# Last attention unit projected before it is normalised, and the second stage's router weights prepared inside attention

## The chip, the cores and the metric

The kernel runs on the 8 cores of one Trainium2 chip. Each core works on one half (512 tokens) of one of the four batch rows; the cores exchange nothing. The metric is the device time of the slowest core in microseconds. Engines are named as in the profile: PE is TensorE, DVE is VectorE, ACT is ScalarE, POOL is GpSimd, SP is SyncE, whose queue issues the DMAs.

## The reference

The program computes a "macaron" layer on x of shape (4, 1024, 128):

```
x = x + 0.5 * ffn(layernorm(x))
x = x + attention(layernorm(x))      # 16 heads of 64, rope, softmax, out_w (1024 x 128)
x = x + 0.5 * ffn(layernorm(x))
```

`ffn` is a mixture of experts. `scores = sigmoid(x @ gate_w.T)` over 64 experts, `sc = scores + gate_bias`, the best 4 of 8 groups, then the best 8 experts; their scores are divided by their sum and multiplied by 2.5. Every expert computes `silu(x @ wg) * (x @ wu) @ wd` with inner width 64, and the results are added with these weights (zero for the experts not chosen). A shared expert of the same shape is added without a weight.

## The kernel before, in words

Three blocks follow each other on every core, with a barrier between them: `ffn_stage` ("ffn1") on all 1024 tokens of the batch row, `attention_stage` ("attn") with keys and values of all 1024 tokens and queries of the core's own 512, and `ffn_stage` again ("ffn2") on those 512. The trace names the tiles of both ffn stages `ffn_...`. Each engine has its own instruction stream, in the order in which the Python code of its block writes it; semaphores tie the streams together.

To keep precision, most products are made of three fp32r products: each operand is split into a rounded part (`_hi`) and the rest (`_lo`), and hi·hi, lo·hi and hi·lo are added up in PSUM. Products on plain fp32 tiles (softmax weights times values, denominators, output projection) are one call in the code and two records in the trace.

**The second ffn stage.** SP first loads `gate_w`, `gate_bias` and `w_shared` (L205 to L207, all on one semaphore `const_in`), then the weights of the 32 pairs of experts (L214, 12 slots), with a small constant, `twice`, behind the second pair (L230). DVE computes the layer norm; PE turns the result over (L494); ACT writes `x_hi` (L314) and DVE `x_lo` (L383). POOL splits the router weights (`gw_hi`, `gw_lo`, L251, L253) and the shared expert (L254, L256) once all three loads are in. Then PE makes the logits, 12 products (L553 to L555), and goes on to the shared expert and 8 pairs (the nine "loose" steps), whose silu and product are kept, while DVE chooses the experts. On ACT the order is: split of the first pair (L307), sigmoid of the logits (L318), then per loose step a silu (L334), a copy (L336) and a split (L307). After the last of them ACT spreads `twice` into `select` (L343), copies the turned routing weights `cw` (L347, L349), DVE finishes `cw` (L474), and PE needs all of it before its next instruction (L528). From there to the end PE has work without a gap.

**Attention.** Eight units of two heads each. The loop runs over steps g; unit U's eight key blocks are steps 8U to 8U+7: `scores(g)`, on ACT the exponential (L906), on PE `values(g)` one step later (L1190). The sums over keys that the softmax divides by are partly formed on DVE (`acc_d`) and POOL (`acc_p`, L825, L828) and finished on PE by `denominators` (L1202), products of a matrix of ones with the sums: every one of 64 partitions then holds the same sum, queries along the free dimension. For units 0 to 6 the reciprocals are taken via DRAM and spread again by DMA (`turn_den`, `store_back`, `spread_back`), and `normalise` (L1038) multiplies. For unit 7 `last_part` does it in four pieces of 128 queries: reciprocal of a 128x128 piece (L1047), multiplication (L1048), then the piece's projection on PE (`output`, L1216) and the addition to x (L1081). `output(0)` to `output(5)` run in PE's gaps during unit 7, `output(6)` and `output(7)` after it.

Of the kernel before, what the change touches and what calls it, by code (L numbers as in the profile page):

```python
# [19 lines left out]
P = 128  # L20
# [27 lines left out]


# [36 lines left out]
def ffn_stage(nc, sem_of, name, x_sb, w_lo, ident, ident_in, dram, cw_dram, tiles, split, load_x, store_x):  # L86
# [6 lines left out]
    group = SEQ // tokens  # L93
    with ExitStack() as ctx:  # L94
# [9 lines left out]
        twice, select = sb("twice", [P, E]), sb("select", [P, 2 * routed, F], F32R)  # L104
        warm = sb("warm", [P, 1])
        gate_w = sb("gate_w", [P, E])
        gate_bias = sb("gate_bias", [P, E])
        gw_hi, gw_lo = sb("gw_hi", [P, E], F32R), sb("gw_lo", [P, E], F32R)
        stat = sb("stat", [P, 3, tiles])
        x_hi, x_lo = sb("x_hi", [P, tokens], F32R), sb("x_lo", [P, tokens], F32R)  # L110
# [4 lines left out]
        sh_raw = sb("sh_raw", [P, W_PAIR])  # L115
        sh_hi, sh_lo = sb("sh_hi", [P, W_PAIR], F32R), sb("sh_lo", [P, W_PAIR], F32R)
# [17 lines left out]
        const_in, twice_in, selected = (sem(n) for n in ("const_in", "twice_in", "selected"))  # L134
        x_in = sem("x_in") if load_x is not None else None
# [4 lines left out]
        shared_split, gw_split = sem("shared_split"), sem("gw_split")  # L140
# [58 lines left out]
        def _(sp):  # L199
# [5 lines left out]
            sp.dma_start(gate_w[:], dram["gate_w"]).then_inc(const_in, 16)  # L205
            sp.dma_start(gate_bias[:], dram["gate_bias"].partition_broadcast(P)).then_inc(const_in, 16)
            sp.dma_start(sh_raw[:], dram["w_shared"]).then_inc(const_in, 16)  # L207
# [18 lines left out]
            for n in range(PAIRS + lead):  # L226
                if n < PAIRS:
                    load_pair(n)
                if n == 1:
                    sp.dma_start(twice[:], dram["twice"]).then_inc(twice_in, 16)  # L230
# [18 lines left out]
        def _(pool):  # L249
            pool.wait_ge(const_in, 48)  # L250
            nc.gpsimd.tensor_copy(gw_hi[:], gate_w[:]).then_inc(gw_split, 1)  # L251
            pool.wait_ge(gw_split, 1)
            nc.gpsimd.tensor_tensor(gw_lo[:], gate_w[:], gw_hi[:].bitcast(F32), ALU.subtract).then_inc(gw_split, 1)  # L253
            nc.gpsimd.tensor_copy(sh_hi[:], sh_raw[:]).then_inc(shared_split, 1)  # L254
            pool.wait_ge(shared_split, 1)
            nc.gpsimd.tensor_tensor(sh_lo[:], sh_raw[:], sh_hi[:].bitcast(F32), ALU.subtract).then_inc(shared_split, 1)  # L256
# [40 lines left out]
        def _(act):  # L297
# [13 lines left out]

            for g in range(subs):
                act.wait_ge(xt_done, g + 1)
                nc.scalar.activation(x_hi[:, cols_of(g)], turn_ps[g][:], ACT.Copy).then_inc(xt_hi, 1)  # L314
# [17 lines left out]
            for k in range(loose):  # L332
# [7 lines left out]
                for n in splits_at(k):  # L340
                    split_high(n)
            act.wait_ge(twice_in, 16)
            nc.scalar.activation(select[:], twice[:, 0:2 * routed].unsqueeze(2).broadcast_to([P, 2 * routed, F]),  # L343
                                 ACT.Copy).then_inc(selected, 1)
# [24 lines left out]
        def _(dve):  # L369
# [17 lines left out]
            dve.wait_ge(const_in, 48)  # L387
# [103 lines left out]
        def _(pe):  # L491
# [13 lines left out]
            def gate(k):  # L505
                n, s, b = pair_of(k), block_of(k), k % 2
                if n == SHARED:
                    pe.wait_ge(shared_split, 2)
# [39 lines left out]
            pe.wait_ge(gw_split, 2)  # L548
# [62 lines left out]
RECIPS = QT  # L611
# [5 lines left out]

OUT_FROM, EARLY_OUT = KB * (UNITS - 1), UNITS - 2
# [5 lines left out]
def attention_stage(nc, sem_of, name, x_sb, ident, dram, rden_dram):  # L624

    with ExitStack() as ctx:
# [16 lines left out]
        x_hi, x_lo = sb("x_hi", [P, SEQ], F32R), sb("x_lo", [P, SEQ], F32R)  # L643
# [22 lines left out]
        den, den_col = sb("den", [P, BANK]), sb("den_col", [P, 2, BANK // P])  # L666

# [4 lines left out]
        const_in, wv_in = sem("const_in"), sem("wv_in")  # L672
        w_in = [sem("w_in0"), sem("w_in1")]
# [76 lines left out]
        def _(sp):  # L750
# [42 lines left out]

            for g in range(FIRST, LAST):
                if unit_at(g, LOAD_AT) is not None and unit_at(g, LOAD_AT) >= 2:
# [11 lines left out]
        def _(pool):  # L807
# [33 lines left out]
            for g in range(FIRST, LAST):  # L841
# [6 lines left out]
                if unit_at(g, SPLIT_LOW_AT) is not None and unit_at(g, SPLIT_LOW_AT) >= 2:  # L848
                    split_low(unit_at(g, SPLIT_LOW_AT))

        @block.scalar
        def _(act):
# [75 lines left out]
            for g in range(FIRST, LAST):  # L928
# [15 lines left out]
                if unit_at(g, SPLIT_HIGH_AT) is not None and unit_at(g, SPLIT_HIGH_AT) >= 2:  # L944
                    split_high(unit_at(g, SPLIT_HIGH_AT))

        @block.vector
        def _(dve):
# [91 lines left out]
            def last_part(n):  # L1040

                U, cols = UNITS - 1, slice(n * BANK // RECIPS, (n + 1) * BANK // RECIPS)
                if n == 0:
                    dve.wait_ge(den_done, UNITS)
                    dve.wait_ge(norm_done, UNITS - 1)
                    dve.wait_ge(o_copied, UNITS)
                seq(nc.vector.reciprocal(rden[:, cols], misc[:, cols]))  # L1047
                nc.vector.tensor_tensor(o_t[:, U, cols], oc[:, U % 2, cols], rden[:, cols], ALU.mult).then_inc(norm_done, 1)  # L1048
# [27 lines left out]
            for n in range(RECIPS):  # L1076
                last_part(n)
            dve.wait_ge(bias_done, 1)
            for n in range(TILES_OWN):
                dve.wait_ge(outp_done, n + 1)  # L1080
                nc.vector.tensor_tensor(x_sb[:, n, :], out_ps[n][:, 0:P], x_sb[:, n, :], ALU.add)  # L1081

        @block.tensor
        def _(pe):
# [109 lines left out]
            def denominators(U):  # L1194
                take_misc(den_copied, U + 1)
                last_unit = U == UNITS - 1
                pe.wait_ge(sum_pool, PER_POOL * U + len(pool_sums(U)))
                pe.wait_ge(sum_dve, PER_DVE * U + 1 + len(dve_sums(U)))
                terms = [acc_p, acc_d[:, U % 2, :, :]] + ([slot(U, KB - 1)] if last_unit else [])
                for n, term in enumerate(terms):  # L1200
# [131 lines left out]
```

## Time and profile before

| | us |
|---|---|
| median of 3 runs | 528.04 (526.82 to 528.38) |
| the profiled execution | 527.88 |
| its slowest core, first to last instruction | 526.1 |
| its other cores | 521.2 to 525.9 |
| PE, DVE, ACT, POOL busy on the slowest core | 467.4, 367.3, 286.8, 264.1 |

The profiled execution is 1.8 us longer than the span of its slowest core; all positions below are microseconds from the start of a core's span. On core 0 attention's last addition to x ends at 426.2, and the second ffn stage begins at 426.5. In a timeline row "x4" means four instructions merged into one row, and the bracket gives how long the engine had been idle and what ended that. PEclk is the granted clock of TensorE as a share of 2.4 GHz: 1.00 is 2.4 GHz, 0.50 is 1.2 GHz.

### The profile page before, as it was taken

What the parts mean: (1) busy time and instruction counts of PE and PEld (TensorE: products, weight loads), DVE (VectorE), ACT (ScalarE), POOL (GpSimd) and SP (SyncE); (2) the same over time, 40 slices, a digit from 0 to 9 for tenths busy, and PEclk for the clock granted to TensorE, in tenths of its full rate; (3) what the DMA queues carried; (4) which work ended last, traced back from release to release, by engine and by line L of the source; (5) the groups of instructions that cost most, each with busy time, mean ns of one, the idle gap of its engine ahead of it and who ended that gap; (6) DMA issues with size and microseconds to landing.
All of it is one profiled execution on the core that took longest, in us unless ns stands there. A gap on an engine that the chain in (4) does not pass through costs nothing. (4 is left out here: it accounts for less than half of the span.)

```text
span 526.1 us, 7104 instructions; the slowest of 8 cores (521.2 to 526.1 us)
## 1 busy us (share of the span) xinstructions
PE 467.4 (89%) x2191; PEld 303.1 (58%) x2191; DVE 367.3 (70%) x616; ACT 286.8 (55%) x467; POOL 264.1 (50%) x193
## 2 busy tenths in 40 slices
PE   1979999999999378699999999999999928799995
PEld 1857788888886265344444444444445416588883
DVE  4587987777776638879788878787851364378663
ACT  3684666666654434255555655555443225867772
POOL 1348766666664311338475656656371201456653
PEclk9997999999999669589999999999999965999998
DMA  6208356765440621220212212111010017097610
GB/s 170 63 15 196 108 151 182 170 166 154 128 110 1 182 55 40 50 51 20 52 44 49 56 35 61 31 51 41 22 22 0 22 29 219 10 208 241 162 47 21
DMA packets 31077, 45.17 MB, mean 86 GB/s; under 512 B 9344, under 2 KB 20608, under 8 KB 30912
## 3 DMA queue, kind: packets, MB, share of 16 engines
q1 hardware_dynamic: 31040, 44.72, 33.1%
q8 instruction: 18, 0.29, 0.3%
q14 instruction: 19, 0.16, 0.1%
HBM read 37.70 MB, written 0.68 MB: 73 GB/s over the span
## 5 line engine op out<-in xcount | busy, mean ns | idle before, releaser
L274 POOL TENSOR_TENSOR ffn_h_lo<-ffn_h,ffn_h_hi 128x512 fp32r<-128x512 f32 x62 | 80.1, 1293 | 63.1 <-ACT ffn_h_hi L330 63.1
L906 ACT ACTIVATE attn_p<-attn_st 128x1024 f32<-128x1024 f32 x64 | 65.5, 1023 | 56.6 <-PE attn_st L1180 55.1
L1006 DVE TENSOR_REDUCE attn_mx<-attn_max 128x2 f32<-128x1024 f32 x60 | 73.1, 1219 | 32.7 <-PE attn_max L1148 32.7
L498 PE MATMUL ffn_bank<-ffn_x_hi,ffn_w_hi 128*128 128x512 f32 x192 | 77.6, 404 | 0.0
L499 PE MATMUL ffn_bank<-ffn_x_hi,w_lo 128*128 128x512 f32 x192 | 77.5, 403 | 0.0
L500 PE MATMUL ffn_bank<-ffn_x_lo,ffn_w_hi 128*128 128x512 f32 x192 | 76.3, 397 | 0.0
L415 DVE TENSOR_TENSOR ffn_sgc<-ffn_bank,ffn_cw_wide 128x512 f32<-128x512 f32 x72 | 49.7, 690 | 32.6 <-ACT ffn_bank L357 32.0
L330 ACT ACTIVATE ffn_h_hi<-ffn_h 128x512 fp32r<-128x512 f32 x96 | 60.0, 625 | 17.1 <-DVE ffn_h L418 11.9
L357 ACT ACTIVATE ffn_bank<-ffn_bank 128x512 f32<-128x512 f32 x72 | 41.9, 582 | 50.0 <-PE ffn_bank L500 49.8
L1190 PE MATMUL attn_o_ps<-attn_p,attn_vp 128*64 128x512 f32 x256 | 69.0, 618 | 0.1
L828 POOL TENSOR_TENSOR attn_acc_p<-attn_acc_p,attn_p 128x1024 f32<-128x1024 f32 x22 | 58.3, 2649 | 11.1 <-ACT attn_p L906 10.7
L418 DVE TENSOR_TENSOR ffn_h<-ffn_sgc,ffn_bank 128x512 f32<-128x512 f32 x80 | 55.0, 687 | 2.9 <-PE ffn_bank L500 0.2
L817 POOL TENSOR_TENSOR attn_t<-attn_t,attn_rope 128x512 f32<-128x512 f32 x24 | 35.0, 1458 | 38.4 <-DMA attn_t<-attn_t 38.3
L261 POOL TENSOR_TENSOR w_lo<-ffn_raw,ffn_w_hi 128x384 fp32r<-128x384 f32 x32 | 33.7, 1059 | 18.6 <-ACT ffn_w_hi L307 18.6
L500 PEld LDWEIGHTS ffn_bank<-ffn_x_lo,ffn_w_hi 128*128 128x128 f32 x192 | 37.4, 195 | 8.9
L498 PEld LDWEIGHTS ffn_bank<-ffn_x_hi,ffn_w_hi 128*128 128x128 f32 x192 | 37.0, 193 | 8.8 <-issue 0.2
L499 PEld LDWEIGHTS ffn_bank<-ffn_x_hi,w_lo 128*128 128x128 f32 x192 | 37.0, 193 | 8.3
L498 PE MATMUL ffn_bank<-ffn_h_hi,ffn_w_hi 128*128 128x512 f32 x96 | 38.4, 400 | 3.1 <-POOL ffn_h_lo L274 3.1
L825 POOL TENSOR_TENSOR attn_acc_p<-attn_p 128x1024 f32<-128x1024 f32 x8 | 19.0, 2381 | 40.5 <-PE attn_misc L1202 38.6
L499 PE MATMUL ffn_bank<-ffn_h_hi,w_lo 128*128 128x512 f32 x96 | 38.0, 396 | 0.0
L500 PE MATMUL ffn_bank<-ffn_h_lo,ffn_w_hi 128*128 128x512 f32 x96 | 37.5, 391 | 0.0
L1172 PEld LDWEIGHTS attn_st<-attn_q_hi,attn_k_hi 64*128 64x128 f32 x128 | 12.1, 186 | 43.9 <-issue 23.4
(193 smaller groups left out, 859.4 us busy)
## 6 DMA issues: line engine op xcount, KB each, us to landing
ffn_cw_wide<-routing SPq DMA_DIRECT2D x72, 256.0 KB, 4.1
ffn_raw<-in_w_pairs SPq DMA_DIRECT2D x64, 192.0 KB, 6.9
attn_t<-attn_t SPq DMA_DIRECT2D x96, 64.0 KB, 2.0
attn_rden<-softmax_sums SPq DMA_DIRECT2D x14, 128.0 KB, 3.3
attn_w_raw<-in_w_kq SPq DMA_DIRECT2D x8, 128.0 KB, 2.6
attn_rope<-in_rope SPq DMA_DIRECT2D x1, 1024.0 KB, 7.1
x_sb<-in_x SPq DMA_DIRECT2D x2, 256.0 KB, 3.6
attn_p<-in_w_v SPq DMA_DIRECT2D x1, 512.0 KB, 4.7
```

The lines of the kernel that those rows point to most:

```text
L274: nc.gpsimd.tensor_tensor(h_lo[:, i % H_RING, :], h[:, i % H_RING, :], h_hi[:, i % H_RING, :].bitcast(F32), ALU.subtract).then_inc(lo_done, 1)
L330: nc.scalar.activation(h_hi[:, i % H_RING, :], src, ACT.Copy).then_inc(hi_done, 1)
L357: nc.scalar.activation(dst, gate_ps[k % 2][:], ACT.Silu).then_inc(silu_done, 1)
L415: nc.vector.tensor_tensor(sgc[:, b, :], silu, factor, ALU.mult).then_inc(t_done, 1)
L418: nc.vector.tensor_tensor(h[:, i % H_RING, :], sgc[:, b, :], up_ps[b][:], ALU.mult).then_inc(h_done, 1)
L498: nc.tensor.matmul(out, hi, mov_hi, start=first, stop=False, **kw)
L499: nc.tensor.matmul(out, lo, mov_hi, start=False, stop=False, **kw)
L500: return nc.tensor.matmul(out, hi, mov_lo, start=False, stop=last, **kw)
L828: nc.gpsimd.tensor_tensor(acc_p[:], acc_p[:], slot(U, kb), ALU.add).then_inc(sum_pool, 1)
L906: nc.scalar.activation(p[:, g % RING, :, :], st[:], ACT.Exp, scale=HD ** -0.5).then_inc(exp_done, 1)
L1006: nc.vector.tensor_reduce(mx[:, qt, :, kh], max_out(U, n)[:], AX.X, ALU.max).then_inc(max_read, 1)
L1190: last = nc.tensor.matmul(o_ps[i * HD:(i + 1) * HD, :], vp[:, kb, at:at + HD], p[:, g % RING, i, :], start=(kb == 0), stop=(kb == KB - 1))
```

## The change

Two parts, in the attention stage and at the start of ffn2.

1. *Tail of attention.* Unit 7 is projected without having been divided. Its denominators are computed with queries on partitions: the sums (128 keys-partial rows x 128 queries) are the stationary operand and one column of ones is the moving one, so that each query's sum stands on its own partition, eight columns in all (4 query tiles x 2 heads). The three terms are no longer together: the one from POOL comes ahead of the last step, the one from DVE ahead of the last `values`, the one from the last exponential after `output(6)`. The projection of unit 7 is made per head (64 rows each), into eight 128x128 pieces of the two score banks; DVE takes one 128x8 reciprocal, and adds each piece to x multiplied by its query's reciprocal (`add_last`). x gets units 0 to 6 before that in four additions (`add_output`).
2. *Constants of ffn2.* `gate_bias` and `twice` now live in a tile of both stages, `consts`, and are loaded in ffn1 alone. `gate_w` and `w_shared` are loaded again during attention, into the freed `w_raw`, at step 47, and split at step 53 (ACT one copy of 128x448, POOL one subtraction) into the part of `xr` in which attention's `x_hi` stood. In ffn2 their loads, POOL's four operations and the waits on them are gone, and `select` is built right after ACT's second table load, ahead of `x_hi`.

```
-            for n in range(RECIPS):
-                last_part(n)
             dve.wait_ge(bias_done, 1)
-            for n in range(TILES_OWN):
-                dve.wait_ge(outp_done, n + 1)
-                nc.vector.tensor_tensor(x_sb[:, n, :], out_ps[n][:, 0:P], x_sb[:, n, :], ALU.add)
+            for n in range(QT):
+                add_output(n)
+            dve.wait_ge(den_done, UNITS)
+            seq(nc.vector.reciprocal(last_rden[:], misc[:, 0:2 * QT]))
+            for i in range(2):
+                for n in range(QT):
+                    add_last(n, i)
...
+            def add_last(n, i):
+                dve.wait_ge(outp_done, QT + 1)
+                dve.wait_ge(dve_seq, n_seq[0] - (QT - 1))
+                n_seq[0] += 1
+                nc.vector.scalar_tensor_tensor(x_sb[:, n, :], last_cols(n, i), last_rden[:, 2 * n + i:2 * n + i + 1],
+                                               x_sb[:, n, :], ALU.mult, ALU.add).then_inc(dve_seq, 1)
...
+            def last_denominators(n):
+                U = UNITS - 1
+                if n == 0:
+                    pe.wait_ge(den_copied, U)
+                    pe.wait_ge(sum_pool, PER_POOL * U + len(pool_sums(U)))
+                if n == 1:
+                    pe.wait_ge(sum_dve, PER_DVE * U + 1 + len(dve_sums(U)))
+                term = (acc_p, acc_d[:, U % 2, :, :], slot(U, KB - 1))[n]
+                for c in range(QT):
+                    for i in range(2):
+                        last = nc.tensor.matmul(misc[:, 2 * c + i:2 * c + i + 1], term[:, i, c * P:(c + 1) * P], ones[:, 0:1],
+                                                start=(n + c + i == 0), stop=(n == 2), skip_group_check=True)
...
+            def last_output():
+                U = UNITS - 1
+                pe.wait_ge(o_copied, UNITS)
+                for n in range(QT):
+                    for i in range(2):
+                        last = nc.tensor.matmul(last_cols(n, i), oc[MINE[i], U % 2, n * P:(n + 1) * P],
+                                                wo[MINE[i], U, :], start=True, stop=True)
...
+            def load_next_stage():
+                sp.wait_ge(w_split, UNITS)
+                sp.dma_start(pre_raw[:, 0:E], dram["gate_w"]).then_inc(pre_in, 16)
+                sp.dma_start(pre_raw[:, E:PRE], dram["w_shared"]).then_inc(pre_in, 16)
...
+                if g == PRE_SPLIT_AT:      # step 53, in the ACT loop; POOL's loop subtracts at the same step
+                    act.wait_ge(pre_in, 32)
+                    act.wait_ge(proj_done, ITEMS * UNITS)
+                    nc.scalar.activation(x_hi[:, PRE_HI], pre_raw, ACT.Copy).then_inc(pre_hi, 1)
...
+            if not first_stage:
+                build_select()
```

What stands on PE from the last step but one of attention to the second ffn stage, before. `attn_o_ps` is `values`, `attn_misc` the denominators, `attn_max`, `attn_proj` and `attn_turned` are the four outputs of `output`:

```order
L1190 MATMUL attn_o_ps<-attn_p,attn_vp 64x512 x4
L1202 MATMUL attn_misc<-attn_acc_p,attn_ones 64x512 x2
L1202 MATMUL attn_misc<-attn_acc_d,attn_ones 64x512 x2
L1202 MATMUL attn_misc<-attn_p,attn_ones 64x512 x2
L1216 MATMUL attn_max<-attn_wo,attn_o_t 128x128 x2
L1216 MATMUL attn_proj<-attn_wo,attn_o_t 128x128
L1216 MATMUL attn_turned<-attn_wo,attn_o_t 128x128
L1216 MATMUL attn_max<-attn_wo,attn_o_t 128x128 x2
L1216 MATMUL attn_proj<-attn_wo,attn_o_t 128x128
L1216 MATMUL attn_turned<-attn_wo,attn_o_t 128x128
```

And now:

```order
L1232 MATMUL attn_o_ps<-attn_p,attn_vp 64x512 x2
L1257 MATMUL attn_misc<-attn_ones,attn_acc_p 128x1 x8
L1257 MATMUL attn_misc<-attn_ones,attn_acc_d 128x1 x8
L1232 MATMUL attn_o_ps<-attn_p,attn_vp 64x512 x2
L1279 MATMUL attn_max<-attn_wo,attn_o_t 128x128 x2
L1279 MATMUL attn_proj<-attn_wo,attn_o_t 128x128
L1279 MATMUL attn_turned<-attn_wo,attn_o_t 128x128
L1257 MATMUL attn_misc<-attn_ones,attn_p 128x1 x8
L1268 MATMUL attn_st<-attn_wo,attn_oc 128x128 x8
```

Sixteen one-column products now stand between the last two `values`, eight more and eight 128x128 ones behind `output(6)`; six products of 512 columns and four of 128x128 are gone.

SP's queue from attention's last swaps to the loads of ffn2, now (`attn_w_raw` takes the two new loads, `attn_rden` is a unit's reciprocals, spread back):

```order
L806 DMA softmax_sums<-attn_den_col 128x2x4
L818 DMA attn_w_raw<-in_gate_w 128x64
L819 DMA attn_w_raw<-in_w_shared 128x384
L813 DMA attn_rden<-softmax_sums 64x512 x2
L801 DMA attn_den_col<-attn_den 128x1x4 x2
...
L205 UNCONDITIONAL_BRANCH
L221 DMA ffn_raw<-in_w_pairs 128x384 x15
```

The two loads stand between the store and the spreading of unit 4's reciprocals; in ffn2 the pairs are now the first thing in the queue, where four loads of constants stood ahead of or among them.

ACT at the start of ffn2, now:

```order
L318 ACTIVATE ffn_warm<-ffn_stat 128x1
L321 ACTIVATE ffn_select<-consts 128x1536
L328 ACTIVATE ffn_x_hi<-ffn_bank 128x512
L315 ACTIVATE ffn_w_hi<-ffn_raw 128x384
L332 ACTIVATE ffn_scores<-ffn_bank 128x256
```

`ffn_select` stood between the last `ffn_w_hi` of the loose steps and `ffn_cw` before; now it stands behind the warm-up and ahead of `x_hi`.

## Rows read from the trace of the kernel before

**Rows 1.** The cores: span and mean granted clock.

```profile
core 0: 526.1 us, clock 0.936
...
core 7: 525.9 us, clock 0.936
```

**Rows 2.** The chain that ended last, core 0: start, us, what.

```profile
427.34 8.56 DMA ffn_sh_raw<-in_w_shared
...
437.06 0.21 PE ffn_bank L554
...
455.64 1.37 ACT ffn_select L343
...
458.28 1.09 PE ffn_bank L528 x2
```

**Rows 3.** Timeline, core 0, start of ffn2: start, us, instruction, [idle before <-releaser].

```profile
427.81 0.91 SPq L214 DMA_DIRECT2D ffn_raw<-in_w_pairs  x2
...
429.55 0.20 ACT L310 ACTIVATE ffn_warm<-ffn_stat 128x1 f32<-128x1 f32 x1
...
431.66 0.60 ACT L314 ACTIVATE ffn_x_hi<-ffn_bank 128x512 fp32r<-128x512 f32 x1 [1.91 <-PE ffn_bank L494]
432.29 0.69 DVE L383 TENSOR_TENSOR ffn_x_lo<-ffn_bank,ffn_x_hi 128x512 fp32r<-128x512 f32 x1 [1.90 <-ACT ffn_x_hi L314]
436.43 0.52 ACT L307 ACTIVATE ffn_w_hi<-ffn_raw 128x384 fp32r<-128x384 f32 x1 [4.17 <-DMA ffn_raw<-in_w_pairs]
...
436.64 0.42 PE L553 MATMUL ffn_bank<-ffn_gw_hi,ffn_x_hi 128*128 128x64 f32 x1 [5.01 <-POOL ffn_gw_lo L253]
...
439.45 0.38 ACT L318 ACTIVATE ffn_scores<-ffn_bank 128x256 f32<-128x256 f32 x1 [2.49 <-PE ffn_bank L555]
```

**Rows 4.** Timelines of core 2 and of core 7, the first logit product.

```profile
431.29 0.39 PE L553 MATMUL ffn_bank<-ffn_gw_hi,ffn_x_hi 128*128 128x64 f32 x1 [1.50 <-DVE ffn_x_lo L383]
...
436.51 0.42 PE L553 MATMUL ffn_bank<-ffn_gw_hi,ffn_x_hi 128*128 128x64 f32 x1 [3.89 <-POOL ffn_gw_lo L253]
```

**Rows 5.** Windows, core 0 twice, then core 7: from:to, us, busy, PEclk, DMA.

```profile
444.00:446.00 2.00, 2.00 (x8) 1.60 (x7) 1.83 (x13) 1.34 (x4) 0.00 (x0) 0.80 0.64 197
...
461.00:462.00 1.00, 1.00 (x4) 0.79 (x3) 0.93 (x2) 1.00 (x3) 0.00 (x0) 0.57 0.21 23
...
442.00:444.00 2.00, 2.00 (x9) 1.60 (x9) 1.73 (x16) 1.97 (x5) 0.00 (x0) 0.99 0.54 200
```

**Rows 6.** Timeline, core 0, end of attention.

```profile
415.27 2.27 PE L1190 MATMUL attn_o_ps<-attn_p,attn_vp 128*64 128x512 f32 x8
415.38 1.02 ACT L906 ACTIVATE attn_p<-attn_st 128x1024 f32<-128x1024 f32 x1 [1.29 <-PE attn_st L1180]
...
416.94 0.14 PEld L1202 LDWEIGHTS attn_misc<-attn_acc_p,attn_ones 128*64 128x64 f32 x2 [0.28 <-issue]
...
420.04 0.71 PE L1216 MATMUL attn_max<-attn_wo,attn_o_t 128*128 128x128 f32 x4
420.16 0.96 DVE L1047 RECIPROCAL attn_rden<-attn_misc 128x128 f32<-128x128 f32 x1 [2.91 <-PE attn_misc L1202]
...
424.94 0.48 DVE L1081 TENSOR_TENSOR x_sb<-attn_max,x_sb 128x128 f32<-128x128 f32 x2
...
425.91 0.29 DVE L1081 TENSOR_TENSOR x_sb<-attn_turned,x_sb 128x128 f32<-128x128 f32 x1 [0.29 <-PE attn_turned L1216]
```

**Rows 7.** Weight loads and their shapes, core 0: ns minimum/median/maximum, first and last.

```profile
L1202 PEld LDWEIGHTS attn_misc<-attn_acc_p,attn_ones x32: 137/137/137, 256.8 to 417.4; 128*64 128x64 f32 x32
...
L1216 PEld LDWEIGHTS attn_max<-attn_wo,attn_o_t x32: 186/190/192, 391.9 to 422.8; 128*128 128x128 f32 x32
```

**Rows 8.** Timeline, core 0, steps 53 and 54 and POOL's sums of unit 6.

```profile
384.56 1.02 ACT L906 ACTIVATE attn_p<-attn_st 128x1024 f32<-128x1024 f32 x1 [1.35 <-PE attn_st L1180]
...
386.93 1.02 ACT L906 ACTIVATE attn_p<-attn_st 128x1024 f32<-128x1024 f32 x1 [1.34 <-PE attn_st L1180]
...
388.03 5.68 POOL L828 TENSOR_TENSOR attn_acc_p<-attn_acc_p,attn_p 128x1024 f32<-128x1024 f32 x2 [1.96 <-ACT attn_p L906]
```

More of the change, by code:

```diff
@@ L93, in ffn_stage @@
     group = SEQ // tokens
+    first_stage = load_x is not None
     with ExitStack() as ctx:
@@ L102, in ffn_stage @@
         gate_ps, up_ps, cwb_ps, y_ps = [bank[0], bank[3]], [bank[1], bank[4]], [bank[2], bank[5]], [bank[6], bank[7]]
[L104 removed]
+        select = sb("select", [P, 2 * routed, F], F32R)
         warm = sb("warm", [P, 1])
[L106 to L108 removed]
+        gate_bias, twice = consts[:, 0, :], consts[:, 1, :]
+        if first_stage:
+            x_hi, x_lo = xr[:, 0, :], xr[:, 1, :]
+            gate_w, sh_raw = sb("gate_w", [P, E]), sb("sh_raw", [P, W_PAIR])
+            gw_hi, gw_lo = sb("gw_hi", [P, E], F32R), sb("gw_lo", [P, E], F32R)
+            sh_hi, sh_lo = sb("sh_hi", [P, W_PAIR], F32R), sb("sh_lo", [P, W_PAIR], F32R)
+        else:
+            x_hi, x_lo = sb("x_hi", [P, tokens], F32R), sb("x_lo", [P, tokens], F32R)
+            (gw_hi, sh_hi), (gw_lo, sh_lo) = ((half[:, 0:E], half[:, E:]) for half in (xr[:, 0, PRE_HI], xr[:, 0, PRE_LO]))
         stat = sb("stat", [P, 3, tiles])
[L110 removed]
         cw, cw_t = sb("cw", [P, tokens], F32R), sb("cw_t", [E, tokens])
@@ L228, in _ @@
                     load_pair(n)
-                if n == 1:
+                if n == 1 and first_stage:
                     sp.dma_start(twice[:], dram["twice"]).then_inc(twice_in, 16)
@@ L310, in _, with build_select @@
             nc.scalar.activation(warm[:], stat[:, 0, 0:1], ACT.Sigmoid)
+            def build_select():
+                nc.scalar.activation(select[:], twice[:, 0:2 * routed].unsqueeze(2).broadcast_to([P, 2 * routed, F]),
+                                     ACT.Copy).then_inc(selected, 1)
+            if not first_stage:
+                build_select()
             for g in range(subs):
@@ L341, in _ @@
                     split_high(n)
-            act.wait_ge(twice_in, 16)
-            nc.scalar.activation(select[:], twice[:, 0:2 * routed].unsqueeze(2).broadcast_to([P, 2 * routed, F]),
-                                 ACT.Copy).then_inc(selected, 1)
+            if first_stage:
+                act.wait_ge(twice_in, 16)
+                build_select()
             for g in range(subs):
@@ L641, in attention_stage @@
         v_ps = [st[:, 0, :], st[:, 1, :], o_ps[:]]
-        x_hi, x_lo = sb("x_hi", [P, SEQ], F32R), sb("x_lo", [P, SEQ], F32R)
+        x_hi, x_lo = xr[:, 0, :], xr[:, 1, :]
         o_t = sb("o_t", [P, UNITS, OWN])
@@ L1239, in _ @@
                     value_bias()
-                if g == KB * UNITS:
-                    denominators(UNITS - 1)
-            for u in range(EARLY_OUT, UNITS):
-                output(u)
+            output(UNITS - 2)
+            last_denominators(2)
+            last_output()
 def macaron(nc, dram, x, out):
```

94 lines of the change are left out of this document (54 added, 40 removed).

## The prediction, made before the changed kernel was run

> **What bounds the kernel now.** I read the list of cores first: the time is the slowest core's, core 0 with 526.1 us and core 7 with 525.9 [rows 1], and the profiled execution is 527.88, 1.78 more than the span. Then the chain of waits on core 0. The reader is to see in it one DMA of 8.56 us, the load of the shared expert, and near the end of the loose steps one ACT instruction, `select`, 1.37 us, on which PE's L528 hangs [rows 2]. Then the timeline around the seam of attention and ffn2. There PE's first logit product starts at 436.64, although `x_lo`, its last operand, is done at 432.29 + 0.69 = 432.98; it waits for POOL's split of the router weights, and that for the DMA [rows 3]. Last, the end of attention: from the last exponential (ends 415.38 + 1.02 = 416.40) PE does `values`, three denominator terms from 416.94 to 420.04, and `output(6)`; then DVE alternates four reciprocals and four products, and the last addition ends at 425.91 + 0.29 = 426.20 [rows 6].
>
> **Part 2a, the constants of ffn2.** Core 2 shows what PE does when the constants are there in time: it is idle 1.50 us between the transposes and the first logit product, and `x_lo` ends that. Core 0 is idle 5.01 and core 7 3.89, both ended by POOL [rows 3, 4]. So the change takes 5.01 - 1.50 = 3.51 us off core 0 and 3.89 - 1.50 = 2.39 off core 7, and nothing off core 2. It is the slowest two that gain; the slowest core will be another draw than today's.
>
> What is late next? ACT's split of the first pair stands ahead of the sigmoid, and on core 0 its load landed only at 436.43, issued at 427.81, some 8.6 us later [rows 3]. Now it is the first thing issued in the stage, which begins at 426.5, 1.3 us earlier: with the same 8.6 us it lands at 435.1. PE's 12 logit products, 0.21 each [rows 2], then run from 433.1 (0.15 behind `x_lo`) to 435.7, so the sigmoid is not held. The second pair is needed some 3 us after that. I cost it at nothing; if the landing were as late as today, the sigmoid would lose 436.43 + 0.52 - 435.7 = 1.2 us.
>
> **Part 2b, `select`.** It leaves the chain: -1.37 us on every core [rows 2]. It now stands after the warm-up, which ends at 429.75, and would end at 431.15 to 431.25; `x_hi` starts at 431.66 [rows 3]. It is hidden by 0.4 us. If that cover goes, at most its 1.4 us return, ahead of `x_hi` instead.
>
> **Part 2c, what the new work in attention costs.** SP issues two loads at step 47, where it waits for unit 4's store anyway. The ACT copy (128x448; the 128x384 split takes 0.52, so 0.6) falls between two exponentials, 384.56 + 1.02 = 385.58 and 386.93: 1.35 us free [rows 8]. POOL's subtraction (an estimated 1.2 us) waits for it and ends near 387.4; then come unit 6's three other sums. The two at 388.03 take 2.84 each, so the first ends near 390.2. The exponential that overwrites its slot is step 56, three steps of 2.37 us behind 384.56, at 391.7 or later. So it costs nothing. The bound on the other side is half a step, 1.2 us.
>
> **Part 2d, the clock.** From the first logit product PE runs at half rate (PEclk 0.50) until 444.8 on core 0 (0.80 over two us is 0.8 us at half) and, by the same reading, 442.04 on core 7 [rows 5]: 8.2 and 5.5 us after their first products [rows 3, 4], costing half of that. The later start moves with it, so the stretch itself stays; which core draws the long one changes. After the 3.25 us gap before L528 (it ends at 458.28 [rows 2]) core 0's clock falls again until 461.86 [rows 5]: 3.4 to 3.6 us of full work at half rate, 1.7 us lost. The gap shrinks by 1.37 to 1.9 us. Whether the clock then falls no trace of before shows; ends are 0 and -1.7, and I take -1.0, since a gap of half the length will on some cores still do it.
>
> **Part 1, the tail.** The question is what a one-column product costs. Before, a term is 2 products of 512 moving columns, (420.04 - 416.94) / 3 = 1.03 us [rows 6]. Now it is 8 products, 16 records, each loading 128 stationary columns. The nearest rows are the logit products: 128 stationary and only 64 moving columns, one each 0.21 us at half clock [rows 2], so 0.107 at the full one. Two bounds: the load of 64 columns lasts 137 ns, that of 128 lasts 190 [rows 7]; 0.053 more for 64 columns says that 128 need 0.107 again, and if only the difference counted, a record costs 0.053. If a load did not overlap its product, a record costs at least 0.19. I take 0.107, the row of the nearest shape: a term is 16 x 0.107 = 1.71 us, 0.7 dearer than before. The low end is 0.85, the high end 3.04.
>
> The Trainium skill ("TensorE: Matmul & The Clock Gate", Back-to-back issue gap) says that a stream of load and matmul pairs with 128 columns sustains about 81 ns a pair. By that page a term would be an estimated 1.30. The trace shows 107 in the nearest rows and does not agree.
>
> The sum on PE, core 0: `values(62)` starts at 415.27 and takes 1.03 (the shape of a term), to 416.30; two terms, to 419.7; `values(63)`, to 420.75 (before it started at 416.40: the two early terms are not in a gap, PE has only 0.1 us there); `output(6)`, 8 records at the same 0.107, to 421.6; last term, to 423.35; `last_output`, 16 records on 64 rows. They cost between 0.85 (if the two heads' halves run beside each other, each in its half of the array) and 1.71; I take 1.3: 424.65, and 0.12 until DVE starts, as at 420.04 and 420.16 [rows 6]. DVE's four additions, the oc copy and the 128x8 reciprocal (0.2) lie beside PE's work. The eight `add_last` follow at 0.20 each (two additions take 0.48, one 0.28 [rows 6]): 8 x 0.20 + 0.08 = 1.7, end 426.5. Before: 426.20. So the tail gains nothing: +0.3. The 4.8 us of reciprocals and products on DVE (420.16 to 424.94) leave the chain, and 3 x 0.7 of PE work, `last_output` and four more additions take their place. With the ends: 426.5 - 3 x 0.86 - 0.45 = 423.5 (-2.7) and, with 0.19 a record, 3 x 1.33 + 1.74 more, 432.2 (+6.0).
>
> **The sum.** Core 0: 526.1 - 3.5 - 1.4 - 1.0 + 0.3 = 520.5. Core 7: 525.9 - 2.4 - 1.4 - 1.0 + 0.3 = 521.4. To the slowest of eight I add 0.8: core 7 had the short stretch at half clock after its start, 5.5 against 8.2 us, and with core 0's it loses 1.35 more; I take a bit over half. Span 522.2, time 522.2 + 1.8 = 524.0. The profiled execution (527.88) is 0.16 below the median of 528.04, so the forecast is 524.0 in median too, 0.8% faster. A measurement of this kernel tells changes over 0.3% (1.6 us) from none: faster is below 526.5, slower above 529.6.
>
> **Rivals.**
> *Cheap one-column products.* If a record costs 0.053, the tail gains 2.7 instead of losing 0.3: 521.0. For it: the moving work is all but nil. Against: the logit products, whose moving part is also small, show 0.107. With 0.08 a record it is about 522.7.
> *Another wait takes the place.* The first pair's load, with eight cores all issuing 15 loads at the stage's first instant, lands as late as today (+1.2), or the DMA and POOL work in attention costs one step (+1.2), or the clock falls before L528 all the same (+0.7): 525.2 to 526.5. For it: 8.6 us landing on core 0 is long and core 2 did not have it, so it comes of sharing. Against: 1.4 us less queue ahead, and the covers above.
> *The other side: loads of stationary columns that are not overlapped.* Place: PE from 416.3 to the end of `last_output`, 64 records, and DVE waits for all of them. At 0.19 a record, the duration of one load, the tail is 5.7 us longer than forecast: 529.7, slower. It decides from (528.04 - 524.0) / 64 = 0.06 above my 0.107 on: at 0.17 a record all gain of part 2 is spent. Against: four records of `output(6)` take 0.71 with their products [rows 6], less than four loads of 0.19 [rows 7] one after another, so they overlap there.
> *The change doesn't do what it says:* PE is not released earlier in ffn2 since `x_lo` is late. Core 2 rules that out, all but by chance.
>
> **How the numbers follow.** Forecast 0.68, between 522.7 and 525.4. Cheap products, 520.8 to 522.7: 0.15. Another wait, 525.2 to 526.9: 0.11. Unoverlapped loads: 0.04; the rest 0.02. The range of 8 in 10 is 521.2 to 526.8. Faster by over 0.3%: 0.68 + 0.15 and half or more of the third, 0.89. Within 0.3%: 0.07. Slower: 0.04.
>
> **What would show it.** In the changed trace: the first logit product on every core is released by `x_lo` after 1.5 us of idle PE; ACT's `ffn_w_hi` ahead of the sigmoid does not wait for its DMA; `select` ends before `x_hi` starts; the gap before L528 is near 1.9 us, with PEclk telling the rest. In the tail, `attn_misc` takes about 1.7 us a term, the last `values` starts near 3.4 us after the last exponential's end instead of at once, and the last addition ends within a microsecond of 10.0 us after it. A tail over 12 us, or a first logit product that waits for a DMA or for ACT, would make the forecast wrong.

## The result: slower by 0.4%, and the profile after

The changed kernel takes 529.89 us in the median against 527.99 for the kernel before (14 executions of each, run side by side): a ratio of 1.004, 95% interval 1.0028 to 1.0053. The forecast was 524.0, 0.8% faster, with a range that ended at 526.8. It was wrong, and on the wrong side. (In some executions of any of these kernels the cores of one die or both show a lower granted clock and the time is some per cent longer; one of each fourteen here is such a one, and every ratio, and every median in the experiments, leaves them out.)

The profiled execution took 531.6 us. Its slowest core is core 1; core 7 is the fastest [rows 1 show before]:

```profile
core 1: 529.8 us, clock 0.929
...
core 7: 520.5 us, clock 0.943
```

To see where the time went I cut each core's span at four marks: the end of the last exponential of attention, the first DVE instruction of ffn2 (L67), the first logit product, and the first product with `select` (L528 before, L544 after). Means over the eight cores, in us, with the kernels of the experiments below in the same table:

| | tail: last exponential to ffn2 | ffn2 to first logit product | logit product to `select` product | from there to the end |
|---|---|---|---|---|
| before | 9.87 | 7.87 | 21.01 | 68.50 |
| changed | 14.43 | 6.53 | 20.06 | 68.16 |
| part2 | 9.99 | 6.54 | 19.95 | 67.93 |
| part1 | 13.58 | 7.63 | 21.23 | 68.24 |
| wide | 11.18 | 6.53 | 19.70 | 67.80 |
| turned | 7.74 | 6.53 | 19.40 | 67.44 |
| halves | 7.72 | 6.53 | 19.72 | 67.85 |
| late_select | 9.95 | 6.53 | 21.57 | 67.70 |
| again | 14.63 | 6.53 | 19.84 | 67.80 |

So part 2 did what it was meant to (columns 2 and 3: -1.34 and -0.95), and the tail took it all and more: +4.56 where I had +0.3. Here is the tail on core 0, as a timeline of the changed kernel (start, us, engine, line, instruction, [idle before <-releaser]); it answers to [rows 6]:

```profile
414.99 1.02 ACT L938 ACTIVATE attn_p<-attn_st 128x1024 f32<-128x1024 f32 x1 [1.29 <-PE attn_st L1222]
...
415.89 1.95 PE L1257 MATMUL attn_misc<-attn_ones,attn_acc_p 128*128 128x1 f32 x16
...
417.70 2.35 PE L1257 MATMUL attn_misc<-attn_ones,attn_acc_d 128*128 128x1 f32 x16
...
419.98 1.97 PE L1232 MATMUL attn_o_ps<-attn_p,attn_vp 128*64 128x512 f32 x4
...
421.88 1.22 PE L1279 MATMUL attn_max<-attn_wo,attn_o_t 128*128 128x128 f32 x4
...
423.75 3.41 PE L1257 MATMUL attn_misc<-attn_ones,attn_p 128*128 128x1 f32 x16
...
427.09 2.08 PE L1268 MATMUL attn_st<-attn_wo,attn_oc 64*128 64x128 f32 x16
...
429.29 2.16 DVE L1087 SCALAR_TENSOR_TENSOR x_sb<-attn_st,attn_last_rden,x_sb 128x128 f32<-128x128 f32 x8 [1.88 <-PE attn_st L1268]
...
431.77 0.87 DVE L67 BATCH_NORM_STATS2 ffn_scores<-x_sb 128x6 f32<-128x128 f32 x4 [0.32 <-PEq L643]
```

The same kind of term, 16 one-column records, takes 1.81 us at first (415.89 to 417.70) and 3.41 at the end. `values`, 1.08 elsewhere, takes 1.97. Nothing waits; PE is busy without a gap. What changed is its clock, as the windows of core 0 show (from:to, us, busy time of PE, PEld, DVE, ACT and POOL with counts, PEclk, DMA share, GB/s):

```profile
416.00:418.00 2.00, 2.00 (x19) 2.00 (x19) 0.69 (x1) 0.01 (x1) 0.00 (x0) 1.00 0.00 1
418.00:420.00 2.00, 2.00 (x17) 1.99 (x16) 0.00 (x0) 0.00 (x0) 0.00 (x0) 0.76 0.00 0
420.00:422.00 2.00, 2.00 (x6) 0.39 (x5) 0.00 (x0) 0.00 (x0) 0.00 (x0) 0.50 0.00 0
...
424.00:426.00 2.00, 2.00 (x11) 2.00 (x11) 0.29 (x1) 0.00 (x0) 0.00 (x0) 0.50 0.00 0
```

The granted clock falls from 1.00 to 0.50 near 419.0, in the second one-column term, in a stretch in which PE is busy for all of every window. Core 5 of the same execution is the comparison: it runs at half only from 418.3 to 421.7, so its last term and the projection are at full clock:

```profile
416.40 1.93 PE L1257 MATMUL attn_misc<-attn_ones,attn_acc_d 128*128 128x1 f32 x16
...
421.87 1.84 PE L1257 MATMUL attn_misc<-attn_ones,attn_p 128*128 128x1 f32 x16
...
423.64 1.16 PE L1268 MATMUL attn_st<-attn_wo,attn_oc 64*128 64x128 f32 x16
...
424.92 2.16 DVE L1087 SCALAR_TENSOR_TENSOR x_sb<-attn_st,attn_last_rden,x_sb 128x128 f32<-128x128 f32 x8 [0.96 <-PE attn_st L1268]
...
427.40 0.87 DVE L67 BATCH_NORM_STATS2 ffn_scores<-x_sb 128x6 f32<-128x128 f32 x4 [0.32 <-PEq L643]
```

Its tail, and core 7's, is 12.68 us. The other six, which stay at half from their first fall to beyond the tail, have 14.4 to 16.1.

The start of ffn2 on core 0 is as forecast ([rows 3] before):

```profile
434.92 1.47 ACT L321 ACTIVATE ffn_select<-consts 128x1536 fp32r<-128x1536 f32 x1
...
436.93 0.60 ACT L328 ACTIVATE ffn_x_hi<-ffn_bank 128x512 fp32r<-128x512 f32 x1 [0.55 <-PE ffn_bank L509]
...
437.42 0.51 ACT L315 ACTIVATE ffn_w_hi<-ffn_raw 128x384 fp32r<-128x384 f32 x1
...
438.31 0.42 PE L570 MATMUL ffn_bank<-xr,ffn_x_hi 128*128 128x64 f32 x1 [1.41 <-DVE ffn_x_lo L397]
```

### The profile page after: what moved, and what is told of

Read it like the earlier page. It is cut to its first block and busy times, and to the rows that moved or that the text cites. A ratio compares the mean times of both kernels' runs of the same rounds, so it can differ in the third digit from the quotient of the medians.

```text
span 529.8 us, 7194 instructions; the slowest of 8 cores (520.5 to 529.8 us)
## 1 busy us (share of the span) xinstructions
PE 474.3 (90%) x2235; PEld 311.5 (59%) x2235; DVE 365.0 (69%) x617; ACT 287.5 (54%) x468; POOL 264.9 (50%) x190
## 5 line engine op out<-in xcount | busy, mean ns | idle before, releaser
L846 POOL TENSOR_TENSOR attn_t<-attn_t,attn_rope 128x512 f32<-128x512 f32 x24 | 36.5, 1523 | 35.8 <-DMA attn_t<-attn_t 35.6
L514 PE MATMUL ffn_bank<-xr,w_lo 128*128 128x512 f32 x128 | 51.3, 401 | 0.0
L513 PE MATMUL ffn_bank<-xr,ffn_w_hi 128*128 128x512 f32 x128 | 51.0, 398 | 0.0
L276 POOL TENSOR_TENSOR ffn_kept_sg<-ffn_kept_sg,ffn_kept_up 128x512 f32<-128x512 f32 x19 | 26.6, 1414 | 48.7 <-DVE ffn_wsum L476 48.7
L515 PE MATMUL ffn_bank<-xr,ffn_w_hi 128*128 128x512 f32 x128 | 50.9, 398 | 0.0
L1190 PE MATMUL attn_max<-attn_k_hi,attn_q_hi 64*128 64x512 f32 x120 | 26.0, 428 | 8.3 <-DVE attn_mx L1042 7.8
L315 ACT ACTIVATE ffn_w_hi<-ffn_raw 128x384 fp32r<-128x384 f32 x64 | 32.7, 515 | 0.7 <-PE ffn_bank L515 0.3
```

The lines of the kernel that those rows point to most:

```text
L513: nc.tensor.matmul(out, hi, mov_hi, start=first, stop=False, **kw)
L514: nc.tensor.matmul(out, lo, mov_hi, start=False, stop=False, **kw)
L515: return nc.tensor.matmul(out, hi, mov_lo, start=False, stop=last, **kw)
```

## The experiments

**First: which part loses, and is it the products?** Theory: the one-column products, though PE is busy with them, let its clock fall. Rivals: the loads of the stationary operand do not overlap; or the new order, or part 2, is what loses. Four kernels tell these apart.

*part2*: the second part of the change alone, with the old tail.

```
-            for n in range(QT):
-                add_output(n)
...
+            for n in range(RECIPS):
+                last_part(n)
```

> Part 2 of the change alone: constants loaded and split in attention, select early, attention's tail as in the kernel before. Both theories agree here, it sizes the part: the tail (last exponential's end to the start of the second ffn stage) stays at 9.9 us, the first logit product comes 6.5 us after the stage's start on every core instead of 6.6 to 10.1, the stretch from it to L528's successor shortens by about 1 us. Over the eight cores that is 2.6 us in the mean; time about 525.3 against 528.0. If instead the lower grant of 0.81 seen in the second ffn stage comes of this part (all cores then reach the dense stretch closer together), that stretch shortens less than 1 us and the time is 526.5 or more.

Measured: 524.24 us against 527.24, ratio 0.9945 (0.9924 to 0.9967). Part 2 alone is a gain of 0.55%; it is not what loses.

*part1*: the first part alone, with the constants of ffn2 as before.

> Part 1 alone: the tail of attention as in the changed kernel, the second ffn stage as before. The tail should be 14.4 us in the mean of the cores instead of 9.9, and the time about 4.5 us above before, 532.5. If tail and part 2 act on each other (the longer tail hides none of the DMA waits, since those loads start after it), the two parts' differences add up: +4.5 and -2.6 to the +1.9 measured.

Measured: 532.2 us, ratio 1.0089 (1.0062 to 1.0116). The tail is 13.58 us in the mean, where 14.4 was expected, and again splits by the clock: 12.66 to 12.70 on the five cores with one short stretch at half in it, 14.4 to 16.0 on the three others. The loss stands without any change in ffn2.

*wide*: the changed kernel, with 64 columns of ones moving instead of one. Loads, counts, order and waits are the same; each product writes 64 equal columns instead of one.

```
-    last = nc.tensor.matmul(misc[:, 2 * c + i:2 * c + i + 1], term[:, i, c * P:(c + 1) * P], ones[:, 0:1],
+    last = nc.tensor.matmul(misc[:, (2 * c + i) * HD:(2 * c + i + 1) * HD], term[:, i, c * P:(c + 1) * P], ones[:],
```

> The changed kernel, but the moving operand of the 24 denominator products is 64 columns of ones instead of 1 (each sum then stands in 64 columns, DVE's reciprocal reads one of them). Weight loads, counts and order are the same. Theory A, the clock falls because the one-column products, though PE is busy with them in the records, hardly move columns: the granted clock stays at 1.00 longer, the tail is 11 to 12 us instead of 14.4, and the time 526.5 to 527.5. Theory B, the tail is long by the number of weight loads alone, and the clock falls for the idle time behind it: tail 14.4, time 529.9, clock as in the changed kernel.

Measured: 525.19 us, ratio 0.9962 (0.9946 to 0.9978). More work per product makes the kernel about 4 us faster than the changed one (0.78% by the two ratios), and faster than the 526.5 to 527.5 us expected. The timeline and then the windows of core 0:

```profile
416.96 2.00 PE L1257 MATMUL attn_misc<-attn_ones,attn_acc_p 128*128 128x64 f32 x16
...
418.80 1.95 PE L1257 MATMUL attn_misc<-attn_ones,attn_acc_d 128*128 128x64 f32 x16
...
422.68 1.90 PE L1257 MATMUL attn_misc<-attn_ones,attn_p 128*128 128x64 f32 x16
...
424.51 1.16 PE L1268 MATMUL attn_st<-attn_wo,attn_oc 64*128 64x128 f32 x16
...
425.79 2.16 DVE L1087 SCALAR_TENSOR_TENSOR x_sb<-attn_st,attn_last_rden,x_sb 128x128 f32<-128x128 f32 x8 [0.97 <-PE attn_st L1268]
```

```profile
418.00:420.00 2.00, 2.00 (x20) 2.00 (x20) 0.00 (x0) 0.00 (x0) 0.00 (x0) 1.00 0.00 0
420.00:422.00 2.00, 2.00 (x13) 1.12 (x13) 0.00 (x0) 0.20 (x1) 0.00 (x0) 1.00 0.00 0
...
424.00:426.00 2.00, 1.67 (x22) 1.41 (x20) 0.42 (x2) 0.00 (x0) 0.00 (x0) 1.00 0.00 0
```

A term costs 1.84 us (416.96 to 418.80), the same as the one-column term at full clock (1.81): at full clock the width is free, and the load sets the pace. With 64 columns the clock stays at 1.00 through the tail (one core falls in its last 0.4 us, when PE is already idle), which is 11.18 or 11.19 us on all eight cores. The order, the number of records and the loads are thereby ruled out as the cause of the fall; what the products move, and the results that they write, which grow with it, is what remains. No run parts these two.

*noden*: leaves out POOL's and DVE's terms of the last unit's denominators; the last term stays, with one column.

> The changed kernel without the denominators' POOL and DVE terms (the 16 one-column products ahead of the last values are left out, the last term is kept), so the softmax of the last unit is divided by part of its sum only. Theory A: the clock stays at 1.00 through the last values and output(6), and the tail shrinks by more than the 3.6 us that the 32 records take at full clock, to 8 or 9 us from 14.4. Theory B: it shrinks by 3.6 to 10.8, with the clock falling as in the changed kernel.

Measured: 521.92 us (one execution). Core 0, the term and two windows that hold it:

```profile
418.82 1.84 PE L1257 MATMUL attn_misc<-attn_ones,attn_p 128*128 128x1 f32 x16
```

```profile
418.00:420.00 2.00, 2.00 (x20) 2.00 (x20) 0.89 (x4) 0.54 (x1) 0.00 (x0) 1.00 0.00 0
420.00:422.00 2.00, 1.76 (x22) 1.55 (x22) 0.33 (x2) 0.00 (x0) 0.00 (x0) 1.00 0.00 0
```

The tail is 7.59 us on every core, less than the 8 or 9 expected, and one term of one-column products by itself, 1.84 us long, does not lower the clock in it. Two terms more at 1.8 give 11.2, the tail of *wide*: the changed kernel's other 3.2 us are the clock.

**Second: a version without narrow products, what ends the tail, and part 2 taken apart.** The kernel before, in 16 executions beside these, takes 527.01 in the median.

*turned*: the changed kernel's order, but the denominators by 512-column products, then turned over by PE. Two terms also move: POOL's to the end of step 62, and that of the last exponential ahead of `output(6)`.

```
-                for c in range(QT):
-                    for i in range(2):
-                        last = nc.tensor.matmul(misc[:, 2 * c + i:2 * c + i + 1], term[:, i, c * P:(c + 1) * P], ones[:, 0:1],
+                for i in range(2):
+                    last = nc.tensor.matmul(misc[i * HD:(i + 1) * HD, :], ones[:], term[:, i, :],
...
+            def turn_last():
+                pe.wait_ge(den_copied, UNITS)
+                pe.wait_ge(o_copied, UNITS)
+                for n in range(QT):
+                    last = nc.tensor.transpose(o_ps[:, n * P:(n + 1) * P], den[:, n * P:(n + 1) * P], ident[:])
+                last.then_inc(last_turned, 1)
```

> The changed kernel with its order of work kept (unit 7 projected undivided, eight scaled additions), but with the denominators in the old form: a matrix of ones stationary, 512 queries moving, 2 products a term; the result copied by ACT and turned over by four PE transposes before the 128x8 reciprocal. POOL's term stands at the end of step 62, in the 1.0 us in which PE waits for the exponential. Theory (the one-column products let the clock fall): the granted clock stays 1.00 up to the stage's start, a term costs 1.03 us and only two of them lie behind the last exponential; summed, values 1.0, term 1.0, values 1.0, term 1.0, output(6) 0.95, transposes 0.35, projection 1.16, eight additions 2.16, 0.3 to the stage: the tail is 9.0 us against 9.87 before and 14.43 in the changed kernel, and the time 524.4 or a little less. Rival (the clock falls because the reordered tail itself is thin, whatever its products): the clock is at 0.50 inside the tail on some cores and the tail is 11 to 14 us, time 526 to 529. Second rival (the term in step 62 delays the last exponential): tail as forecast, but the last exponential ends 0.5 to 1 us later.

Measured: 521.83 and 523.1 us in two executions, too few for an interval; *halves*, which differs from it in one order, has one. Core 0:

```profile
410.27 1.02 ACT L938 ACTIVATE attn_p<-attn_st 128x1024 f32<-128x1024 f32 x1 [2.20 <-PE attn_st L1223]
...
411.07 1.03 PE L1257 MATMUL attn_misc<-attn_acc_p,attn_ones 128*64 128x512 f32 x4
...
413.26 1.02 ACT L938 ACTIVATE attn_p<-attn_st 128x1024 f32<-128x1024 f32 x1 [1.97 <-PE attn_st L1223]
...
414.07 1.03 PE L1257 MATMUL attn_misc<-attn_acc_d,attn_ones 128*64 128x512 f32 x4
...
415.78 1.03 PE L1257 MATMUL attn_misc<-attn_p,attn_ones 128*64 128x512 f32 x4
...
417.74 0.60 PE L1267 MATMUL attn_o_ps<-ident,attn_den 128*128 128x128 f32 x4
...
418.27 1.16 PE L1276 MATMUL attn_st<-attn_wo,attn_oc 64*128 64x128 f32 x16
...
419.55 2.16 DVE L1088 SCALAR_TENSOR_TENSOR x_sb<-attn_st,attn_last_rden,x_sb 128x128 f32<-128x128 f32 x8 [0.96 <-PE attn_st L1276]
```

The tail is 7.74 us on every core, 2.1 less than before, and the clock stays at 1.00 in it but for a last half microsecond on three cores. My 9.0 was too much by a slip: `values` of step 62 runs beside the last exponential, not behind it, which is 1.0. Projecting unit 7 before it is divided was sound: even with POOL's 1.03 us back behind the last exponential the tail would be an estimated 8.8 (7.74 + 1.03), still below 9.87. The one-column products were not. The second rival has a part of the truth: the two exponentials stand 2.99 us apart (410.27 to 413.26), 2.31 in *wide*, so POOL's term in step 62 gives 0.7 us back.

*halves*: as *turned*, but the first head's four tiles are projected and signalled before the second's.

```
-                for n in range(QT):
-                    for i in range(2):
+                for i in range(2):
+                    for n in range(QT):
                         last = nc.tensor.matmul(last_cols(n, i), oc[MINE[i], U % 2, n * P:(n + 1) * P],
                                                 wo[MINE[i], U, :], start=True, stop=True)
-                last.then_inc(outp_done, 1)
+                    last.then_inc(outp_done, 1)
```

> As the kernel with the turned denominators, but PE projects the first head's four tiles, signals, and then the second's, and DVE starts its first four additions on the first signal. Theory (DVE's eight additions of 0.27 us are what ends the tail, and PE's 16 records need 1.16 us): they start 0.3 to 0.58 us earlier and the tail shortens by that, 0.3 if the records cost 0.107 when the two heads' halves no longer alternate, 0.58 if they keep 0.073. Rival (alternation is what makes them cheap, and the bank is held longer): no gain at all, tail within 0.1 us of the other. The time differs from it by under what can be told in either case; the trace decides.

Measured: 521.98 us, ratio 0.9903 (0.9885 to 0.9921), the best of all. But the tail is 7.72 against 7.74, so the halves bring nothing; the gain is that of the order and of the wide products. On core 0:

```profile
421.56 1.71 PE L1276 MATMUL attn_st<-attn_wo,attn_oc 64*128 64x128 f32 x16
...
422.82 2.16 DVE L1088 SCALAR_TENSOR_TENSOR x_sb<-attn_st,attn_last_rden,x_sb 128x128 f32<-128x128 f32 x8 [0.95 <-PE attn_st L1276]
```

The same 16 records take 1.71 us when one head follows the other, 1.16 when they alternate, and DVE starts 1.26 us behind PE's start instead of 1.28. So the rival was right that nothing is gained, and the single records show why. Within a head they start 0.11 us apart in both orders (the second 0.21 behind the first). In *turned* the other head's record starts less than 0.01 us behind (418.27 and 418.27, 418.48 and 418.49), so that the two heads run side by side. One head alone therefore takes as long as both: in *halves* its last record ends at 422.71, 1.15 behind the start. That "the bank is held longer" no row shows.

*late_select*: *part2*, with `select` built where it stood before.

```
-            if not first_stage:
-                build_select()
...
-            if first_stage:
-                act.wait_ge(twice_in, 16)
-                build_select()
+            if first_stage:
+                act.wait_ge(twice_in, 16)
+            build_select()
```

> The second part alone (constants loaded and split in attention, tail of attention as before), but select built where it stood before, behind the loose steps. Theory (select is 1.37 us on the path and lets the clock fall before L528): the gap of PE before L528 is 3.25 us again instead of 1.87, the stretch from the first logit product to L528 is 1.1 to 1.4 us longer than the 19.95 of the second part alone, and the time is 1.4 to 2.0 us above its 525.36, 526.8 to 527.4. The first logit product stands 6.53 us behind the stage's start as before the undoing. Rival (the gain came from the earlier start of the loose steps, and select is hidden by something else): under 0.5 us of difference.

Measured: 525.85 us against 527.01, ratio 0.9982 (0.9968 to 0.9997). PE's first product with `select`, on core 0 of *late_select*, then of *part2*:

```profile
455.51 0.93 PE L542 MATMUL ffn_bank<-ffn_cw,ffn_select 128*128 128x512 f32 x2 [3.25 <-DVE ffn_cw L487]
```

```profile
449.99 0.73 PE L544 MATMUL ffn_bank<-ffn_cw,ffn_select 128*128 128x512 f32 x2 [1.88 <-DVE ffn_cw L489]
```

The gap is 3.25 us again, and the two stretches from the first logit product to the end add up to 89.27 against 87.88, 1.39 more: that is `select`'s 1.4 and nothing beside it. (The first of them is 1.62 longer, the second 0.23 shorter.) The time moves by 0.37% between the two ratios, 2.0 us, at the upper end of the 1.4 to 2.0 expected; the two medians, 525.85 and 524.24, are 1.6 apart.

*again*: the changed kernel a second time.

> The changed kernel once more, for its granted clock. Its first profile shows stretches at 0.81 of the full clock on every core in the second ffn stage, which no other kernel's shows. If they belong to this kernel, they stand there again; if they belong to the execution, this one has none. In both cases the tail is 12.7 us on cores whose clock is at half for one stretch of 3.4 us in it and 14.4 to 16.1 on the others, and the time 528.5 to 531.6.

Measured: 529.04 us in its one execution; a tail of 12.68 us on core 0 and 14.2 to 16.1 on the others, and no stretch at 0.81 at all (last section).

## Why the prediction was wrong, step by step

**Part 1, the tail: the step that failed.** It said +0.3 us and the tail is 4.56 longer. Some sizes in it were off, and one thing was missing.

- *A record.* I had 0.107; it is 1.81 / 16 = 0.113 at full clock. Three terms of 1.71 became 1.81 to 1.84, +0.3 to 0.4 in all. Neither bound (0.053 and 0.19) came true. By the Trainium skill ("TensorE: Matmul & The Clock Gate", Back-to-back issue gap), which has about 0.081 for a pair of load and product with 128 moving columns, it would be an estimated 0.081; the trace has 0.113, and that decides.
- *DVE's additions.* I took 0.20 each, from a pair at 0.48 and one at 0.28 [rows 6]; eight take 2.16, 0.27 each, +0.5. The rows were read rightly, and plain additions still follow each other by 0.20 (417.74 and 417.94 on core 0 of *turned*); but the new instruction multiplies as well, and the rows gave no price for that.
- *PE's other work.* `output(6)` takes 1.00 where I had 0.86 (416.74 to 417.74 in *turned*). `last_output` was smaller than forecast, 1.16 against 1.3; my low bound named what happens, the two heads side by side, but at 0.11 a record and with the start and end of a stream on top.
- *The clock.* This is the large one, and the sum had no term for it: every price in it was a full-clock price. The step treated a full PE as a fast PE. Part 2d did ask what the clock does, but only where PE waits. The clock fell in the tail of the changed kernel on all eight cores; *wide*, with the same loads in the same order, has 11.18 us and no fall. The difference, 3.25 us of the tail, is what the clock costs there. Behind the tail it costs little: *again*, the changed kernel without the stretches at 0.81, has 19.84 up to the `select` product against 19.70 and 67.80 from there on, the same as *wide*.

So +4.56 is 1.3 of work at full clock (*wide* against before, 0.3 of it forecast) and 3.25 of clock. With the tail at 11.2 the time would have been that of *wide*, 525.19 against 527.24, still faster than before; the clock alone turned the gain of the whole change into a loss. But even then part 1 as built costs and does not give: *wide*'s ratio, 0.9962, is above *part2*'s 0.9945. The prediction had named its own sign, "a tail over 12 us", and that is what came: 12.7 to 16.1.

**Part 2a, the constants: right in its mechanism.** The first logit product is released by `x_lo` 6.53 us after the start of ffn2 on every core, where before it was 6.62 to 10.14. Idle PE ahead of it is 1.41, forecast 1.50. ACT's first split follows `x_hi` and does not wait for its DMA (437.42). On average this is worth less than on the two slowest cores: 1.34.

**Part 2b, `select`: right.** It is hidden: it ends at 434.92 + 1.47 = 436.39, and ACT is idle 0.55 us until PE's transposes let `x_hi` start; I had 0.4. Undoing it costs 1.39 us in the trace.

**Part 2c, the loads and splits inside attention: right.** From the first exponential of attention to the last it is 190.94 us in the mean of the cores, 191.06 before.

**Part 2d, the clock before L528: a second step that failed, by most of its 1.0 us.** The forecast took 1.37 for `select` and 1.0 more for the clock, since the gap would be shorter. From the first logit product to the end *part2* is 1.63 us shorter than before (87.88 against 89.51). *late_select*, which keeps the 3.25 us gap, has 0.24 of that; `select` and the shorter gap together bring the other 1.39, and `select` alone accounts for it. Half of PE's busy time at half clock, which is the work that the clock takes, shows the same by place, in the mean of the cores:

| | first logit product to `select` product | from there to the end |
|---|---|---|
| before | 3.3 | 2.4 |
| late_select | 4.0 | 1.7 |
| part2 | 3.7 | 1.4 |

Behind L528 *part2* loses 1.0 less than before, but 0.7 of that *late_select* has too, with the long gap, and ahead of L528 both lose more than before. Seven of *part2*'s eight cores still fall behind L528. Where the shorter gap does save some work of the clock, the time does not follow: behind L528 *part2* is 0.23 longer than *late_select*; 0.2 of it is a wait of PE for DVE's L426 that is not there in *late_select*. Before, five cores lost 2.65 to 3.10 behind L528, as did three of *part1*; no core of *part2* or *late_select* does. That went with the earlier constants; why, no run here shows.

All of part 2 was to bring 4.3 us (528.04 - 524.0, and the 0.3 of the tail) and brought 2.9 (0.55%). The 1.0 of this step is most of the 1.4 that is missing; the rest, the draw of the slowest core included, no run separates.

**The rivals.** The one on the other side gave 529.7 us, close to what came, by a mechanism that is not there: the loads do overlap, at 0.113 us a record against 0.19 for a load alone, and at full clock they cost the same whether one or 64 columns follow. I gave it 0.04. Of *another wait* only the last item came, the clock that falls behind L528 all the same. A number that comes out near for another reason is no support for the reason.

**The draw of the slowest core.** The eight spans of the changed kernel reach from 520.5 to 529.8, wider than before (521.2 to 526.1), since the clock cost each core's tail a different amount: 12.7 to 16.1 us. Those of *wide* lie within 519.9 and 522.8.

## What to carry to other kernels

A stream of very narrow products can keep PE busy at every instant and still bring its clock to half, and the price falls on whatever follows: in a forecast, give every rearranged stretch on PE its own line for the clock, not only the gaps. Widening the moving operand was free here (1.84 against 1.81 us a term) because the load of the stationary operand sets the pace; wide products with a few transposes behind them, and one term moved into a gap, were better still. And when a change of two parts comes out near zero, run each alone first: here one gained 0.55% and the other lost 0.9%.

## What the runs showed of the hardware that was not expected

*A full PE with a falling clock.* In the windows above PE is busy for 2.00 of 2.00 us, its weight loads for 1.99 where the granted clock falls, and it falls to 0.50, 1.2 GHz. What went before it: on 6 of the 8 cores all 32 one-column records of the two terms, on core 0 some 28 and on core 1 some 25. *again* and *part1* repeat it, on all eight cores each. On six cores it stayed there through 512-column and 128-column products too.

*Alternating halves of the array.* 16 records on 64 rows take 1.16 us when the two halves alternate, since then the two streams run side by side, and 1.71 when they do not. The Trainium skill ("TensorE: Matmul & The Clock Gate", The mechanism) says that a load overlaps running products only where their row groups differ. The difference between the two orders agrees with it. The second half of the rule does not fit: on the same rows, too, a record with its load of 0.19 us starts every 0.11 us, with 64 rows in *halves* as with 128 in the one-column terms. The measurement decides: loads overlap there too.

*A third granted clock.* In the profile of the changed kernel all eight cores ran for some microseconds at 0.81 in ffn2, in its densest stretch, and the four of the second die also in ffn1 and near 201. Core 0 of that execution, twice, and core 1 of *again*:

```profile
464.00:466.00 2.00, 2.00 (x9) 1.66 (x8) 0.54 (x1) 0.58 (x2) 2.00 (x2) 0.81 1.07 230
...
472.00:474.00 2.00, 2.00 (x10) 1.64 (x9) 1.10 (x2) 1.39 (x3) 2.00 (x2) 1.00 1.07 370
```

```profile
464.00:466.00 2.00, 2.00 (x10) 1.64 (x9) 1.89 (x4) 0.91 (x3) 0.53 (x1) 1.00 1.08 209
```

Products of 512 columns stand 0.26 us apart there instead of 0.23. The same kernel run *again* has none of it, nor has any of the other eight traces, so it belongs to that execution and not to the change; its last stretch, 68.16 us, is 0.36 above that of *again*. The Trainium skill (same page, "Seeing it yourself") tells of a limiter that takes a whole die to 13/16 of the clock, which is 0.81; all four cores of each die show it here, beginning within 3.4 us of each other by each core's own start, and that agrees. The page has it held while the load lasts, and there the trace differs: on core 0 it ends at 471.2, with PE busy for all of the windows around it.
